# Preparation and attention in one block, and TensorE in cycles of three score groups

### Which function is being tuned?

```python
q, k, v = (heads(ln(x) @ W) for W in (Wq, Wk, Wv))
q, k = rope(rmsnorm(q, qw)), rope(rmsnorm(k, kw))
a = softmax(q @ k.T / 4 + causal) @ v
x = x + ln(merge(a) @ Wo)
h = silu(x1 @ w1.T * s1) * (x1 @ w2.T * s2)          # x1 = ln(x)
h = gelu(h @ h1.T * t1); h = gelu(h @ h2.T * t2)
return x + ln(h @ w3.T * s3)
```

### Which lines change?

Preparation and attention become one block, in which each engine goes from its last instruction of the one to its first of the other behind semaphores alone. Tiles are taken in the order of attention's need, second sequence first and pieces from the last to the first, without loops. V is stored padded in DRAM and loaded by piece from there, in place of copies by GpSimd. The last two turns of Q and K stand among the first scores. TensorE's cycle is three groups of scores and three of values, with a lag of three in place of four. The general attention moves behind the branch in `ffn`; weights are rounded by quarters of a chunk. The diff, cut to its core:

```diff
-LAG = 4
+LAG = 3
+CYCLE = 3
...
-        prep(nc, g, ...)
-        unbounded_attention(nc, g, ...)
-        attention(nc, g, ...)
+        first = prep(nc, g, ...)
+        heads = attention(nc, g, ..., first)
+        with nc.Block() as block:
+            @block.sync
+            def _(sp):
+                first.sync(sp)
+                heads.load_chunk(sp, 0)
+                heads.sync(sp)
...
+            @block.tensor
+            def _(pe):
+                first.tensor(pe)
+                heads.tensor(pe)
...
 def prep(...):
+        for it in range(NPIECE):
+            store_v(it, 0)
+            if it > NQT:
+                load(it - 1)
+            store_parts(it, 0)
+            store_v(it, 1)
+            store_parts(it, 1)
+        sp.wait_ge(parts_out[0], NPIECE * 64)
+        sp.wait_ge(v_out[0], NPIECE * 16)
+        load(NPIECE - 1)
...
 def attention(...):   # TensorE
-                    for i in range(0, NGR, 2):
-                        for k in range(i, i + 2):
+            for i in range(0, NGR, CYCLE):
+                for k in range(i, i + CYCLE):
                     if k + NSB < NGR:
                         scores(u, k + NSB)
                     elif not last:
                         scores(u + 1, k + NSB - NGR)
+                if first and i == 0:
+                    prepared.turn_qk(pe, prepared.n - 1)
+                if first and i == LAG:
+                    pe.wait_ge(prepared.lo_ready, prepared.n)
-                        for k in range(i, i + 2):
+                for k in range(i, i + CYCLE):
                     if k >= LAG:
                         values(u, k - LAG)
                     elif not first:
                         values(u - 1, NGR + k - LAG)
...
+        pe.wait_ge(prepared.v_ready, prepared.n)
+        scores(0, 0)
+        pe.wait_ge(prepared.xnT_ready, prepared.n)
+        scores(0, 1)
+        prepared.turn_qk(pe, prepared.n - 2)
+        pe.wait_ge(prepared.rb_ready, prepared.n)
+        pe.wait_ge(prepared.sq_ready, prepared.n)
+        scores(0, 2)
```

More of the change, by code:

```diff
@@ L169 @@
 NSB = 3
-LAG = 4
+LAG = 3
+CYCLE = 3
+assert NGR % CYCLE == 0 and LAG % CYCLE == 0
 assert NGR % NPB == 0 and NGR % NSB == 0
@@ L216, in build @@
         g.V = work("V", [P, TPB, QH, STRIP])
[L219 to L228, removed]
+        g.o_sb = [work(f"o_sb{i}", [P, QW]) for i in range(2)]
+        g.den = work("den", [P, QW])
+        g.o_norm = [work(f"o_norm{i}", [P, QW]) for i in range(2)]
+        g.staged = work("staged", [P, W_CHUNK])
+        g.probs = [work(f"probs{i}", [P, 2 * QW]) for i in range(NPB)]
+        after = Arena(nc, work_at)
         g.Wo = after("Wo", [P, DC, D])
@@ L241, in build @@
         g.xfT = after("xfT", [P, DC, QW])
[L242 to L324, removed]
@@ L325, in prep @@
+        first = prep(nc, g, Arena(nc, weights_at), work_at, Arena(nc, work.at), x, wq, wk, wv, qw, kw, cos, sin,
+                     qk_parts, v_all)
+        heads = attention(nc, g, x, wo, wffn, w1s, w2s, h1s, h2s, w3s, qk_parts, v_all, attn_t, first)
         with nc.Block() as block:
@@ L327, in _ @@
             def _(sp):
[L328 to L340, removed]
@@ L343, in parts @@
[L343 to L351, removed]
@@ L375, in _ @@
-                pool.memset(g.V[:], 1.0).then_inc(pads_ready, 1)
-                def body(it, first, last):
-                    for j in range(TG):
-                        s = j % 2
-                        pool.wait_ge(rb_ready, at(it, TG, j + 1))
-                        pool.tensor_tensor(rc[:, s, :], ra[:, s, :], rb[:, s, :], ALU.add).then_inc(rc_ready, 1)
-                        pool.wait_ge(rc_ready, at(it, TG, j + 1))
-                        pool.wait_ge(ri_ready, at(it, TG, j + 1))
-                        wait(pool, tq_ready, at(it, TG, j - 1))
-                        pool.tensor_tensor(rd[:, s, :].rearrange("p (g d) -> p g d", d=HD),
-                                           rc[:, s, :].rearrange("p (g d) -> p g d", d=HD),
-                                           ri[:, s, :].unsqueeze(2).to_broadcast([P, 2 * H, HD]),
-                                           ALU.mult).then_inc(rd_ready, 1)
@@ L391, in _ @@
-                peeled(pool, NG, body)
+                first.gpsimd(pool)
+                heads.gpsimd(pool)
             @block.scalar
             def _(act):
-                def half_std(half):
-                    ts = slice(2 * half * TG, 2 * (half + 1) * TG)
-                    act.wait_ge(var_ready, half + 1)
-                    nc.scalar.activation(std[:, ts], mv[:, ts, 1], ACT.Sqrt, bias=eps[:, 0:1]).then_inc(std_ready, 1)
-                act.wait_ge(eps_ready, 2)
-                half_std(0)
@@ L459, in _ @@
-                put_hi(NG - 1, TG - 1)
+                first.scalar(act)
+                heads.scalar(act)
+            @block.tensor
+            def _(pe):
+                first.tensor(pe)
+                heads.tensor(pe)
             @block.vector
             def _(dve):
-                step = Chain(dve, passed, dve_step)
-                def half_stats(half):
-                    ts = slice(2 * half * TG, 2 * (half + 1) * TG)
-                    dve.wait_ge(x_in[half], 16)
-                    for t in range(ts.start, ts.stop):
-                        step.add(nc.vector.bn_stats(stats[:, t, :], X[:, t, :]))
-                    step.join()
-                    for t in range(ts.start, ts.stop):
-                        step.add(nc.vector.bn_aggr(mv[:, t, :], stats[:, t, :]))
-                    step.join()
-                    dve.nop().then_inc(var_ready, 1)
-                    dve.wait_ge(std_ready, half + 1)
-                    step(nc.vector.reciprocal(rstd[:, ts], std[:, ts]))
-                    nc.vector.scalar_tensor_tensor(out=nmr[:, ts], in0=mv[:, ts, 0], scalar=-1.0, in1=rstd[:, ts],
-                                                   op0=ALU.mult, op1=ALU.mult).then_inc(norm_ready, 1)
@@ L480, in _ @@
-                half_stats(0)
-                dve.wait_ge(tab_in, 64)
-                step(nc.vector.tensor_scalar(nw[:, 0, :], nw_raw[:, 0, :], HD ** -0.5, None, ALU.mult))
-                step(nc.vector.tensor_copy(nw[:, 1, :], nw_raw[:, 1, :]))
-                half = HD // 2
-                for qk in range(2):
-                    for a in range(2):
-                        own = nw[:, qk, a * half:(a + 1) * half].unsqueeze(1).to_broadcast([P, TPB, half])
-                        other = nw[:, qk, (1 - a) * half:(2 - a) * half].unsqueeze(1).to_broadcast([P, TPB, half])
-                        dst = slice(a * half, (a + 1) * half)
-                        step(nc.vector.tensor_tensor(T1[:, :, qk, dst], C[:], own, ALU.mult))
-                        step(nc.vector.scalar_tensor_tensor(out=T2[:, :, qk, dst], in0=S[:],
-                                                            scalar=1.0 if a else -1.0, in1=other,
-                                                            op0=ALU.mult, op1=ALU.mult))
@@ L559, in _ @@
-                body(0, True, False, False)
-                dve.wait_ge(x_in[2], 16)
-                dve.wait_ge(x_in[3], 16)
-                with dve.Fori(1, NG - 3) as it:
-                    body(it, False, False, True)
-                with dve.Fori(NG - 3, NG - 1) as it:
-                    body(it, False, False, False)
-                body(NG - 1, False, True, False)
-                put_lo(NG - 1, TG - 2)
-                put_lo(NG - 1, TG - 1)
-            @block.tensor
-            def _(pe):
-                pe.wait_ge(ident_ready, 2)
-                def turn_x(it, j):
-                    s = j % 2
-                    pe.wait_ge(xn_ready, at(it, TG, j + 1))
-                    wait(pe, xnT_ready, at(it, TG, j - 1))
-                    for c in range(DC):
-                        ins = pe.transpose(p_tp[s][:, c, :], xn[:, s, c * P:(c + 1) * P], ident[:])
-                    ins.then_inc(xt_ready, 1)
-                def turn_qk(it, j):
-                    s = j % 2
-                    pe.wait_ge(rd_ready, at(it, TG, j + 1))
-                    wait(pe, lo_ready, at(it, TG, j - 1))
-                    for c in range(4):
-                        ins = pe.transpose(p_tq[s][:, c, :], rd[:, s, c * P:(c + 1) * P], ident[:])
-                    ins.then_inc(tq_ready, 1)
-                def body(it, first, last):
-                    for j in range(TG):
-                        s = j % 2
-                        if not (last and j == TG - 1):
-                            turn_x(*ahead(it, j + 1))
-                        pe.wait_ge(xnT_ready, at(it, TG, j + 1))
-                        wait(pe, rb_ready, at(it, TG, j - 1))
-                        for c in range(DC):
-                            pe.matmul(p_qk[s][:], xnT[:, s, c, :], W[:, c, 0:2 * D], start=(c == 0),
-                                      stop=(c == DC - 1))
-                        wait(pe, v_ready, at(it, TG, j - 1))
-                        for c in range(DC):
```

(319 more changed lines are left out.)

1053 lines of the change are left out of this document (493 added, 560 removed).

### What did one profiled run look like?

One profiled execution on the slowest core, in us unless ns is written; L12 is line 12 of the kernel. 1 busy time (PEld: TensorE's weight loads), 2 busy tenths in 40 slices (PEclk: granted clock), 3 DMA queues, 4 the chain that ended last, 5 costly groups with the idle time before them and its releaser, 6 DMA issues. The chain is left out here.

```text
span 1395.8 us, 25169 instructions
## 1 busy us (share of the span) xinstructions
PE 1323.1 (95%) x7554; PEld 829.7 (59%) x7554; DVE 740.0 (53%) x1340; ACT 754.4 (54%) x1019; POOL 201.1 (14%) x394
## 2 busy tenths in 40 slices
PE   5996699999999999999499999999999999999996
PEld 3664233333333333333388888888888888888885
DVE  5986035446374534343673573845628466383633
ACT  3765599999999999999231221312213122231311
POOL 2675122222231313221000000000000000000000
PEclk9998699999999999999799999999999999999999
DMA  5467324343433223320210010100101001010000
GB/s 147 151 203 230 112 63 136 111 122 102 131 99 116 78 89 98 91 78 5 61 53 0 1 46 0 45 0 0 45 0 45 0 7 38 0 45 0 0 16 17
DMA packets 72220, 90.19 MB, mean 65 GB/s; under 512 B 17120, under 2 KB 49504, under 8 KB 70752
## 3 DMA queue, kind: packets, MB, share of 16 engines
q1 hardware_dynamic: 71088, 88.16, 21.2%
q10 hardware_dynamic: 1072, 1.31, 0.3%
HBM read 62.16 MB, written 27.26 MB: 64 GB/s over the span
## 5 line engine op out<-in xcount | busy, mean ns | idle before, releaser
L989 ACT ACTIVATE probs<-p_sc 128x1024 f32<-128x1024 f32 (+1 forms) x576 | 505.8, 1024 | 9.3 <-PE p_sc L1009 6.5
L1028 PE MATMUL p_o<-probs,V 128*32 128x512 f32 (+3 forms) x2560 | 326.4, 542 | 0.0
L1009 PEld LDWEIGHTS p_sc<-QT,KT 64*128 64x128 f32 x1280 | 113.2, 187 | 254.4 <-ACT probs L989 224.7
L1009 PE MATMUL p_sc<-QT,KT 64*128 64x512 f32 (+3 forms) x1280 | 226.9, 423 | 20.2 <-ACTq L982 15.8
L1476 ACT ACTIVATE temp<-bank,S_scales 128x512 f32<-128x512 f32 x128 | 86.6, 688 | 293.4 <-PE bank L1402 291.0
L1402 PE MATMUL bank<-ha_s,Wr 128*128 128x512 f32 x1024 | 240.6, 396 | 0.0
L1402 PE MATMUL bank<-hb_s,Wr 128*128 128x512 f32 x1024 | 240.2, 395 | 0.0
L1402 PEld LDWEIGHTS bank<-ha_s,Wr 128*128 128x128 f32 x1024 | 192.9, 188 | 44.8
L1402 PEld LDWEIGHTS bank<-hb_s,Wr 128*128 128x128 f32 x1024 | 192.1, 188 | 45.0
L1078 DVE COPY o_sb<-p_o 128x512 f32<-128x512 f32 x32 | 22.0, 688 | 287.7 <-PE p_o L1028 287.7
L947 POOL TENSOR_SCALAR_AFFINE_SELECT probs<-probs 128x256 f32<-128x256 f32 (+1 forms) x288 | 112.2, 408 | 393.3 <-ACT probs L989 385.6
(11 more groups left out here) (98 smaller groups left out, 898.5 us busy)
## 6 DMA issues: line engine op xcount, KB each, us to landing
QT<-qk_parts SPq DMA_DIRECT2D x256, 64.0 KB, 2.3
KT<-qk_parts SPq DMA_DIRECT2D x256, 64.0 KB, 2.2
staged<-wffn SPq DMA_DIRECT2D x11, 1024.0 KB, 4.8
qk_parts<-hi SPq DMA_DIRECT2D x32, 256.0 KB, 2.4
qk_parts<-lo SPq DMA_DIRECT2D x32, 256.0 KB, 2.7
X<-x SPq DMA_DIRECT2D x4, 1024.0 KB, 7.6
attn_t<-o_norm SPq DMA_DIRECT2D x128, 32.0 KB, 1.6
at_in<-attn_t SPq DMA_DIRECT2D x8, 512.0 KB, 3.7
```

Source lines behind the costliest of these rows:

```text
L989: nc.scalar.activation(probs[i % NPB][:, 0:n], p_s[i % NSB][:, 0:n], ACT.Exp).then_inc(probs_ready, 1)
L1009: ins = pe.matmul(p_s[i % NSB][:, n * QW + c:n * QW + c + w], KT[rows, h // 2, kb * P:(kb + 1) * P], QT[rows, h // 2, qt * QW + q0:qt * QW ...
L1028: ins = pe.matmul(p_o[order % 2][h * STRIP:(h + 1) * STRIP, q0:q0 + w], V[:, kb, h, :], probs[i % NPB][:, n * QW + c:n * QW + c + w], star ...
```

### What were the times without the change?

| | |
|---|---|
| time, median of 3 runs | 1399.56 us (1398.79 to 1399.74) |
| the profiled execution's own time | 1397.56 us |
| its span | 1395.8 us |
| TensorE matmul busy | 1323.1 us (95%), 7554 instructions |
| ScalarE busy | 754.4 us (54%), 1019 instructions |
| VectorE busy | 740.0 us (53%), 1340 instructions |
| GpSimd busy | 201.1 us (14%), 394 instructions |
| mean granted TensorE clock | 0.977 |

### What happened to the run time?

Change in run time: +2.9%.

The kernel became slower: 1440.84 us (median of 4 runs, 1436.42 to 1442.70) against 1399.65 us, a ratio of 1.0288 (95% interval 1.026 to 1.0315). The profiled execution took 1439.71 us, with a span of 1438.0 us.

The account below looks back on a forecast made before the run. The prediction took ScalarE's exponentials to bound attention, and nothing to bound the gap between preparation and attention. 1399.6 - 20 (earlier start) + 14 (slower TensorE cycle) = 1393.6, so about 1393 us, range 1373 to 1420.

Parts of the forecast that it names:

- an earlier start worth 20 us: Between preparation and attention: removing the gap starts attention 22 us earlier, less some 2 us TensorE wait; -20 us.
- a slower cycle worth 14 us: TensorE's cycle in attention: three groups take 2.6 to 2.75 us against ScalarE's 2.64; 0.07 us lost a cycle, +14 us.
- Four value products run beside one another on four strips of 32 columns, six take two rounds.: TensorE's value bursts in attention: three groups' six products last two rounds, not one and a half; 1.7 to 1.85 us.
- The rest of the one merged block costs nothing.: Merged preparation and attention: not stated in the prediction, whose sum holds only -20 us and +14 us.
- The strongest way to the other side: TensorE's cycle in attention: full 1.85 us rounds plus hand-over make 2.85 us, +38 us, 1418 us; slower had chance 0.35.

### Why was the prediction wrong?

The forecast was 1393 us, made of an earlier start worth 20 us and a slower cycle worth 14 us. The kernel took 1440.8 us against 1399.7.

The main cause of the outcome is the cycle of three groups: put alone into the kernel before, it made that kernel 2.1% slower (1426.7 us against 1396.5), +30 us. The second cause is a wait in the SP queue, which issues the transfers of Q, K, V and the weights: it stood until VectorE had rounded the last chunk of weights. A second staging buffer alone took that wait away: the changed kernel then took 1419.4 us in place of 1440.8, about 20 us less.

- *Four value products run beside one another on four strips of 32 columns, six take two rounds.* Right. Six take 1.84 us, four on four strips 0.99 us; with a cycle of two, but a strip used twice in each burst, four took 1.84 us as well, and that kernel 1518.5 us (one execution) against 1396.5. The Trainium skill's page "TensorEngine Tiling (Array Packing)", in "Key Properties", says that different tiles can load weights and multiply in parallel; the trace agrees, with four products in 0.99 us. It also shows two products on one tile following one another, at 1.84 us.
- *Scores of 0.9 us and values of 1.7 to 1.85 us make 2.6 to 2.75 us, so 0.07 us is lost a cycle, 14 us in all.* Here the prediction failed: the mechanism was right, and the term mis-sized. The burst was at the upper end, 1.84 us, and the scores took 0.9 to 1.1 us: the third group of a cycle has to wait until ScalarE has read the buffer three groups back, and the weight loads show that wait, 0.22 to 0.36 us. Single cycles took 2.78 to 2.94 us, on average 2.83 us over an undisturbed unit, against 2.66 us for three groups before: 0.17 us lost a cycle and not 0.07. Over 192 cycles that was 32 us by the trace (4.0 us a unit), and the kernel before with the cycle and lag of three alone became 30 us slower.
- *The first scores need only the last copy of V, so attention starts 22 us earlier, 20 us with one late piece.* Half right: it started 16.4 us earlier. In the trace ScalarE waited 6.1 us for a store of V that had left behind sixteen loads of Q and K in the queue.
- *The rest of the one merged block costs nothing.* This was never said, but the sum took it for granted, and here it failed too. In its new order the SP queue waited for VectorE's rounding ahead of pieces of Q and K, 56.0 us in ten waits, where the kernel before shows no such wait. Five of eight units lost 3.7 to 5.8 us each, 22.5 us. Part of that is TensorE's clock: after a wait of 3.4 us it was at half (1.2 GHz) for about 5 us.
- *The strongest way to the other side: a cycle of 2.85 us, +38 us, 1418 us.* The cycle did come to nearly that, 2.83 us. The range ended at 1420 because the late pieces were not in it: with the second staging buffer the kernel took 1419.4 us. That this lies so near 1418 is partly chance, as the cycle cost 30 to 32 us and not 38, and the start gave 16.4 us and not 20.

The terms do not simply add. A transfer arrives at a time that the queue sets, so a slower TensorE hides part of its lateness: with the cycle of two put back alone the changed kernel took 1417.4 us, and TensorE's waits for pieces of K rose from 15.6 to 30.5 us. With both causes taken out, 1403.1 us against 1398.2 were left. The start won 17.5 us, and over the eight units it was given back; TensorE waited 18.5 us for late pieces of K there. In the trace the last pieces of a unit leave some 1 us later than before, behind a transfer of V and a slower rounding; that was not tried alone.

### What carries over to other kernels?

Where products share TensorE by column strips, count the products on the fullest strip in each burst, not the products: groups should be batched so that every burst fills all strips equally, here in twos and not in threes. Before a wait is put into a DMA queue, look at what stands behind it: here pieces of K that were only just in time before passed the wait on to TensorE, and a stretch at half the clock followed. And a head start is worth only what the later stage, fed by the same queue, can keep.

### What did the runs show of the hardware?

- A burst of six value products on four strips and one of four products with one strip used twice took the same 1.84 us; an even burst of four took 0.99 us. Each product takes a weight tile of 128 x 32 and 512 columns of data, in float32.
- A wait of 3.4 us in the middle of the attention was followed by about 5 us at a granted clock of 0.50 (1.2 GHz), in which a value burst took 3.6 us in place of 1.8.
- Sending a transfer later to spare the queue a wait cost 39 us (1479.3 us against 1440.8), while VectorE stood 44.7 us in five waits for data and TensorE 28.4 us in five waits for VectorE.
